# Opening of a hybrid scan kernel: the step sizes spread by TensorE and the decays kept in PSUM

## What was changed

In the opening alone, `delta` no longer goes through DRAM. TensorE multiplies `delta` by 0/1 matrices (`to_rows`, made by ScalarE from the identity in buffers that are free then) and so spreads each group over the states, two matmuls of 512 columns a group, into three PSUM banks (`pd`, `pm`, `pu`) by turns. ScalarE reads them there and writes the decays to PSUM as well (two pairs of banks of `ps`); the scans take their decay operand from PSUM and `dx_rows` from SBUF. `delta * x` still comes through DRAM, but in four buffers (the two of `d_rows` are free now), and the one of group 0 is spread by TensorE too. Beside this: the constants `sel` and those of attention are built later on GpSimd, so that `gn_rstd` comes ahead of them; the matmuls of `x_dbl` and `dt` have a bank for each half; the copy of z stands behind the convolution; and ScalarE runs a small Exp right after the Ln of softplus. The per-slot lists are rewritten as one table per block and engine; for the blocks behind the opening they give the same order as before.

```diff
+OPENING = {
+    "PE": {
+        (0, "turned"): [("x_turn",), ("group_sums",), ("in_proj",), ("x_dbl", 0), ("x_dbl", 1), ("dt", 0), ("dt", 1)],
+        (0, "output"): [("spread_delta", 0), ("spread_delta_x",), ("spread_delta", 1), ("spread_delta", 2)],
+        (1, 0): [step for g in SCAN_GROUPS[3:] for step in (("spread_delta", g), ("y_sum", g - 3))],
+        (1, 1): [("y_sum", g) for g in SCAN_GROUPS[-3:]],
+        (1, "spread"): [("y_norm",), ("y_turn",), ("y_out",)],
+    },
+    "DVE": {
+        (0, "turned"): [("x_turn",), ("group_sums",), ("in_proj",), ("silu",), ("x_dbl", 0), ("x_dbl", 1),
+                        ("dt", 0), ("dt", 1), ("softplus", 0), ("softplus", 1), ("softplus_log",)],
+        (1, 0): [("scan", g) for g in SCAN_GROUPS],
+        (1, "spread"): [("y_copy",), ("y_norm",), ("y_turn",), ("y_out",)],
+    },
+    "ACT": {
+        (0, "turned"): [("in_proj",), ("x_dbl", 0), ("x_dbl", 1), ("softplus", 0), ("softplus", 1),
+                        ("softplus_log",)],
+        (1, 0): [("decays", g) for g in SCAN_GROUPS],
+    },
+    "POOL": {
+        (0, "turned"): [("group_sums",), ("silu",)],
+        (1, 0): [("times_C", g) for g in SCAN_GROUPS],
+        (1, "spread"): [("y_norm",), ("y_out",)],
...
+        to_rows = [buf[0:INNER, :, :].rearrange("p t c -> p (t c)")[:, 0:3 * 128].rearrange("p (g m) -> p g m", g=3)
+                   for buf in (x2, v_tok, v2, hT)]
...
-        def scan_constants(pool, link):
-
-            link(nc.gpsimd.memset(sel[:], 0.0))
+                nc.vector.memset(ps[:, 2, 0:2 * TOKENS:TOKENS], 0.0)
+                nc.vector.memset(ps[:, 3, TOKENS - 1:2 * TOKENS:TOKENS], 0.0)
+        def group_constants(link):
...
-            pool.wait_ge(consts, 1)
+        def scan_constants(pool, link):
+            link(nc.gpsimd.memset(sel[:], 0.0))
...
+            dx_bufs = [buf[:, :] for buf in dx_rows]
+            if opening:
+                dx_bufs += [buf[:, :, :].rearrange("p k l -> p (k l)") for buf in d_rows]
+            ahead = len(dx_bufs)
+            spread_banks = [pd, pm, pu]
+            decay_banks = [ps[:, 2:4, :], ps[:, 0:2, :]]
...
-                        sp.wait_ge(d_done, 1)
-                        sp.dma_start(t["delta"], delta[:, :, :].rearrange("c k l -> c (k l)")
-                                     ).then_inc(d_out, 16)
...
+                        if opening:
+                            sp.wait_ge(dx_out, 16)
+                            for g in range(1, GROUPS):
+                                if g >= ahead:
+                                    sp.wait_ge(scan_done, g - ahead + 1)
+                                sp.dma_start(dx_bufs[g % ahead],
+                                             every_state(t["delta_x"], g)).then_inc(dx_in[g % ahead], 16)
+                        for g in range(GROUPS if not opening else 0):
...
+                        bank = ps[:, half_paths, :] if opening else py
                         if half_paths == 0:
                             pe.wait_ge(xs_done, 1)
-                        else:
+                        elif not opening:
...
+                        bank = (pm, pu)[half_paths] if opening else py
                         if half_paths == 0:
                             pe.wait_ge(xd_copied, 2)
-                        else:
+                        elif not opening:
...
+                    def spread_delta(g):
+                        if g == 0:
+                            pe.wait_ge(to_rows_set, 1)
+                            pe.wait_ge(d_done, 1)
+                        for h in range(2):
+                            n = 2 * g + h
+                            if n >= len(spread_banks):
+                                pe.wait_ge(decay_done, n + 1 - len(spread_banks))
+                            nc.tensor.matmul(spread_banks[n % len(spread_banks)][:, :], to_rows[g // 3][:, g % 3, :],
+                                             flat(delta)[:, 2 * TOKENS * h:2 * TOKENS * (h + 1)],
+                                             start=True, stop=True).then_inc(d_spread, 1)
+                    def spread_delta_x():
+                        pe.wait_ge(dx_done, 1)
+                        for h in range(2):
+                            nc.tensor.matmul(decay_banks[1][:, h, :], to_rows[0][:, 0, :],
+                                             flat(delta_x)[:, 2 * TOKENS * h:2 * TOKENS * (h + 1)],
+                                             start=True, stop=True).then_inc(dx_spread, 1)
...
+                        if not opening:
+                            nc.vector.tensor_copy(z_gate[:, :, :], py[:, TOKENS:TOKENS + TILES * INNER]
+                                                  .rearrange("p (t c) -> p t c", t=TILES)).then_inc(z_copied, 1)
...
+                        if opening:
+                            nc.vector.tensor_copy(z_gate[:, :, :], py[:, TOKENS:TOKENS + TILES * INNER]
+                                                  .rearrange("p (t c) -> p t c", t=TILES)).then_inc(z_copied, 1)
...
-                        dve.wait_ge(silu_e, 2)
+                        dve.wait_ge(silu_e, 1 if opening else 2)
...
+                    def scan_from_psum(g):
+                        if g == 0:
+                            dve.wait_ge(bc_in, 16 * 2)
+                        else:
+                            dve.wait_ge(dx_in[g % ahead], 16 * (g // ahead + (g % ahead > 0)))
+                        dx, decays = dx_bufs[g % ahead], decay_banks[g % 2]
+                        if g >= held:
+                            dve.wait_ge(y_part, g - held + 1)
+                        if g > 0:
+                            link(nc.vector.tensor_tensor(dx, dx, B_rows[:, :], ALU.mult))
+                        for h, both in enumerate((slice(0, 2 * TOKENS), slice(4 * TOKENS - 1, 2 * TOKENS - 1, -1))):
+                            if g == 0:
+                                dve.wait_ge(dx_spread, h + 1)
+                                now = slice(2 * TOKENS * h, 2 * TOKENS * (h + 1))
+                                link(nc.vector.tensor_tensor(dx[:, now], decay_banks[1][:, h, :], B_rows[:, now],
+                                                             ALU.mult))
+                            if g == 0 and h == 1:
+                                nc.vector.memset(ps[:, 0, 0:2 * TOKENS:TOKENS], 0.0)
+                                nc.vector.memset(ps[:, 1, TOKENS - 1:2 * TOKENS:TOKENS], 0.0).then_inc(reset_done, 1)
+                            dve.wait_ge(decay_done, 2 * g + h + 1)
+                            ins = nc.vector.tensor_tensor_scan(
+                                flat(states[g % held])[:, both],
+                                decays[:, h, ::(1, -1)[h]], dx[:, both], 0.0, ALU.mult, ALU.add)
+                        ins.then_inc(scan_done, 1)
                     def scan(g):
+                        if opening:
+                            scan_from_psum(g)
+                            return
...
+                        if opening:
+                            for n, rows_of in enumerate(to_rows):
+                                of_groups = ident[0:INNER, 0:INNER].rearrange("p (c g) -> p g c", g=GROUPS)
+                                ins = nc.scalar.activation(
+                                    rows_of.rearrange("p g (n c) -> p g n c", n=STATE),
+                                    of_groups[:, 3 * n:3 * n + 3, :].unsqueeze(2)
+                                    .to_broadcast([INNER, 3, STATE, PACK]), ACT.Copy)
+                            ins.then_inc(to_rows_set, 1)
+                            sc.wait_ge(conv_done, 1)
+                            nc.scalar.activation(conv_e, conv, ACT.Exp, scale=-1.0).then_inc(silu_e, 1)
...
+                        if opening:
+                            nc.scalar.activation(gn_sq[:, 0:1], half[0:CGROUP, 0:1], ACT.Exp)
...
+                    def decays_in_psum(g):
+                        if g == 0:
+                            sc.wait_ge(rates, 3)
+                        if g == 1:
+                            sc.wait_ge(reset_done, 1)
+                        if g >= 2:
+                            sc.wait_ge(scan_done, g - 1)
+                        for h in range(2):
+                            n = 2 * g + h
+                            sc.wait_ge(d_spread, n + 1)
+                            spread = spread_banks[n % len(spread_banks)]
+                            for k in range(2):
+                                at = g * PATHS + 2 * h + k
+                                rest = slice(TOKENS * k + 1 - h, TOKENS * (k + 1) - h)
+                                ins = nc.scalar.activation(decay_banks[g % 2][:, h, rest], spread[:, rest],
+                                                           ACT.Exp, scale=a_neg[:, at:at + 1])
+                            ins.then_inc(decay_done, 1)
                     def decays(g):
-                        if opening and g == 0:
-                            sc.wait_ge(rates, 3)
```

(313 more changed lines are left out.)

158 lines of the change are left out of this document (45 added, 113 removed).

## The computation

```python
dts = jax.nn.softplus(dts + dt_projs_b[None, :, :, None])        # delta, (B, 4, 96, 256)
As = -jnp.exp(A_logs).reshape(K, DI, N)
def step(h, inp):
    u_t, d_t, B_t, C_t = inp
    dA = jnp.exp(d_t[..., None] * As)                            # the decay
    h = h * dA + (d_t * u_t)[..., None] * B_t[:, :, None, :]
    y = jnp.einsum('bkcn,bkn->bkc', h, C_t)
    return (h, y)
```

## The kernel as it stood

| what | value |
|---|---|
| median of 3 runs | 907.14 us (902.18 to 909.41) |
| profiled execution, its span | 906.1 us, 904.1 us |
| opening: GpSimd's gn_rstd awaited by VectorE, until | 5.27 us, 18.38 us |
| opening: last scan input (delta_x) ready | 51.67 us |
| opening: B_rows and C_rows issued, to landing | 39.47 us and 40.17 us, 7.2 us and 10.9 us |
| opening: d_rows awaited by ScalarE before the first decay | 9.15 us |
| opening: first dx_rows x B_rows begins, last scan ends | 60.74 us, 125.55 us |
| opening: last group sum ends on TensorE | 131.76 us |
| next block begins | about 144.8 us |
| 62 to 125 us: VectorE, GpSimd, TensorE, ScalarE busy of 63 us | 61.85, 34.93, 32.67, 18.71 us |
| 62 to 125 us: granted TensorE clock | 0.79 |

### One profiled run, no edit

How to read it: one execution, slowest core, us unless ns; L and a number is a source line. 1 busy time by engine, 2 the same in 40 slices (tenths; PEclk the granted TensorE clock), 3 DMA queues, 4 the chain that set the end, 5 groups by cost and what they waited for, 6 DMA issues and landing times. The chain is left out here.

```text
span 904.1 us, 8598 instructions
## 1 busy us (share of the span) xinstructions
PE 634.5 (70%) x3104; PEld 422.4 (47%) x3104; DVE 570.0 (63%) x931; ACT 306.4 (34%) x571; POOL 215.5 (24%) x184
## 2 busy tenths in 40 slices
PE   1405556583557768885878788967888878887597
PEld 1201114342322347464534565655446656765486
DVE  3559964666689845775699658675998444533210
ACT  0133303122323204256254232555443234343131
POOL 5215540131234410103244201022343110000100
PEclk9999656575678759787899888888889898999789
DMA  6988810035567100048274000364660000000000
GB/s 151 285 189 197 194 39 9 1 36 130 124 139 180 30 9 1 9 65 209 67 178 115 14 5 0 46 169 108 152 162 9 0 1 1 1 1 9 1 1 9
DMA packets 28623, 68.87 MB, mean 76 GB/s; under 512 B 5152, under 2 KB 12976, under 8 KB 28592
## 3 DMA queue, kind: packets, MB, share of 16 engines
q1 hardware_dynamic: 28592, 68.47, 32.6%
HBM read 60.33 MB, written 3.93 MB: 71 GB/s over the span
## 5 line engine op out<-in xcount | busy, mean ns | idle before, releaser
L1536 POOL TENSOR_TENSOR state<-state,C_rows 128x1024 f32<-128x1024 f32 x42 | 113.3, 2697 | 203.1 <-DVE state L1112 203.1
L1112 DVE TENSOR_TENSOR_SCAN state<-decay,dx_rows 128x512 f32<-128x512 f32 x84 | 127.6, 1559 | 12.7 <-PE py L679 8.9
L679 PE MATMUL py<-state,sel 128*96 128x512 f32 x168 | 100.2, 735 | 46.7 <-POOL state L1536 46.6
L1401 ACT ACTIVATE decay<-d_rows,a_neg 128x255 f32<-128x255 f32 x192 | 81.4, 496 | 132.1 <-DMA d_rows<-delta_dram 96.1
L750 PE MATMUL pd<-w_dn,act 128*128 128x192 f32 x480 | 90.5, 343 | 3.7 <-ACT act L1414 3.7
L1105 DVE TENSOR_TENSOR dx_rows<-dx_rows,B_rows 128x1024 f32<-128x1024 f32 x48 | 74.4, 1551 | 21.4 <-DMA dx_rows<-delta_x_dram 21.4
L750 PEld LDWEIGHTS pd<-w_dn,act 128*128 128x128 f32 x480 | 82.7, 200 | 7.1 <-ACT act L1414 4.6
L679 PEld LDWEIGHTS py<-state,sel 128*96 128x96 f32 x168 | 30.8, 197 | 94.7 <-POOL state L1536 57.8
L734 PE MATMUL pu<-fT,w_up 128*128 128x256 f32 x180 | 61.6, 426 | 12.1 <-ACT act L1414 11.7
L532 PE MATMUL ps<-hT,w_qkv 96*96 96x256 f32 x128 | 44.1, 519 | 33.9 <-DVE hT L1255 33.2
L905 PE MATMUL pm<-probs,v_aug 128*32 128x256 f32 (+1 forms) x384 | 52.2, 397 | 13.8 <-DVE inv_den L1314 8.2
(11 more groups left out here) (230 smaller groups left out, 1151.8 us busy)
## 6 DMA issues: line engine op xcount, KB each, us to landing
d_rows<-delta_dram SPq DMA_DIRECT2D x48, 512.0 KB, 6.6
dx_rows<-delta_x_dram SPq DMA_DIRECT2D x48, 512.0 KB, 5.2
w_dn<-exp_w_dram SPq DMA_DIRECT2D x1, 2304.0 KB
B_rows<-xdbl SPq DMA_DIRECT2D x4, 512.0 KB, 7.0
C_rows<-xdbl SPq DMA_DIRECT2D x4, 512.0 KB, 10.8
w_up<-exp_w_dram SPq DMA_DIRECT2D x1, 1536.0 KB
delta_dram<-delta SPq DMA_DIRECT2D x4, 384.0 KB, 3.0
delta_x_dram<-delta_x SPq DMA_DIRECT2D x4, 384.0 KB, 3.4
```

The lines of the kernel that those rows point to most:

```text
L679: mm = nc.tensor.matmul(py[0:INNER, :], sel[:, first:first + INNER], flat(states[g % held])[:, paths], start=False, stop=(g == GROUPS - 1) ...
L1112: ins = nc.vector.tensor_tensor_scan(flat(states[g % held])[:, both], flat(decay[g % 2])[:, both], dx_rows[g % 2][:, both], 0.0, ALU.mult, ...
L1401: ins = nc.scalar.activation(decay[g % 2][:, k, rest], d_rows[g % 2][:, k, rest], ACT.Exp, scale=a_neg[:, at:at + 1])
L1536: nc.gpsimd.tensor_tensor(now, now, C_rows[:, :], ALU.mult).then_inc(sc_done, 1)
```

## On the chip

New time over old: 0.9663, so faster.

The changed kernel takes 876.23 us, median of 4 runs (869.52 to 878.27), against 905.43 us for the kernel before in the same comparison. The ratio is 0.9663, 95% interval 0.9595 to 0.973: 3.4% faster. The profiled execution took 875.49 us, its span is 873.8 us. The opening ends (the next block issues its first load) at 114.08 us instead of 144.75 us, 30.7 us earlier, and the span is 30.3 us shorter: the blocks behind took 759.7 us after and 759.4 us before, so in these two profiles nothing was given back there.

A forecast was written before the change was run, and what follows sets the result against it. TensorE was taken to bound the opening at 3.9 us a group; 11 groups from about 55 us end scans near 98 us and sums near 102 against 131.76, so 907 - 29 = 878 us; predicted 879 us, range 870 to 893.

The forecast's parts named there:

- VectorE and GpSimd take turns when a VectorE instruction has two SBUF operands, and not when one is in PSUM: Opening's scans: with decays in PSUM they run beside GpSimd, so a group falls from 5.56 to 3.53 us on VectorE.
- TensorE would set the pace at 3.9 us a group: Opening's scan groups: two more 512-column matmuls per group make TensorE's work 2 x 1.96 = 3.92 us at full clock.
- The 1.96 us of a pair of matmuls: Opening, TensorE: full-clock time of two 512-column matmuls, the size of a group sum, counted twice per group.
- A busy TensorE would hold the full clock: Opening: kept that busy, TensorE holds full clock after the first groups, so the pace is 3.9 us.
- The way to a slower kernel: Opening at TensorE half clock: 7.46 us a group, sums to about 143 us, time about 918 us; over 1% slower 0.04.
- Group 0 starts when C_rows land: Opening's start: B_rows and C_rows land at about 51 us, so group 0 starts there instead of at 60.74 us.
- the rows of group 1 at 55 us: Opening's start: the dx_rows of group 1 come at about 55 us.
- The earlier gn_rstd: Opening's start: gn_rstd no longer waits behind sel, about 4.5 us.
- The sum: Opening: 11 groups x 3.9 us end scans near 98 us, group sums near 102 against 131.76; 907 - 29 = 878 us.
- the gain reached the end whole: Tail and later blocks: the same, behind a barrier, so the whole 29 us reach the end.

## Looking back

### Why the prediction was right

The main cause of the 3.4% is that the scans read their decays from PSUM and no longer take turns with GpSimd. With the decays put back in SBUF and everything else left changed, two scans went from 2.34 to 4.36 us, a group from 3.49 to 5.52 us, the opening ended 21.7 us later, and the kernel took 894.06 us instead of 876.23. The other 9 us of the 30.7 us by which the opening got shorter come mostly from its earlier start: the second group, the first of the steady pace, begins at 58.27 us instead of 65.06 us. Which part of the change brings that was not run by itself, except that the earlier gn_rstd does not (below).

- **VectorE and GpSimd take turns when a VectorE instruction has two SBUF operands, and not when one is in PSUM: right.** It was read from one pair of rows in another block, in which the two instructions overlapped for only 0.23 us, so it was thin ground. It held for all 24 scans of the opening (1.196 to 1.224 us each, with or without GpSimd busy beside them). The Trainium skill, "SBUF — State Buffer", section "Who interferes with whom", says the same: two SBUF inputs contend with a GpSimd instruction that reads SBUF, at most one (outside the two-port modes) does not, and issue order decides who blocks. The traces agree on these points. In the changed kernel the product with B_rows starts 0.16 us ahead of GpSimd's and takes 1.20 us while GpSimd's takes 3.25; in the kernel before with its decays in PSUM, where rows came late, the product with B_rows started second and took up to 3.24 us.
- **TensorE would set the pace at 3.9 us a group: wrong, by size.** VectorE sets it, at 3.49 us (33.66 of 34 us busy). The 1.96 us of a pair of matmuls was taken as the price of each pair in a row. But that row also holds the end of the last matmul, which the next one overlaps: queued behind each other, matmuls of 512 columns start 0.86 us apart, and four of them are 3.44 us, under VectorE's 3.49 us. Over 11 groups this made the forecast 4.3 us too long. It is a near thing all the same: TensorE was busy for 31.48 of 34 us. That VectorE is the limit shows in the run with sel built ahead of gn_rstd: TensorE, held up for a few us, then went at 3.44 us a group until it had caught up, and VectorE stayed at 3.50.
- **A busy TensorE would hold the full clock: right for this profile.** The granted clock was 1.00 from 62 to 96 us, the level of 2.4 GHz, against 0.79 in the stage before with its gaps. The way to a slower kernel, 7.46 us a group at the lower level, did not happen; only the first spreads, after idle time, ran at about 2 us instead of 1.02 us each, and what VectorE waited for then was transfers. It is no certainty: with sel built ahead of gn_rstd the clock fell to 0.50 from 66 to 70 us of the same stage, at no cost to VectorE's pace. The price at the lower level, 3.73 us a pair, was read from a pair beside which the profile gives a granted clock of 1.00; the pairs of 3.73 us at 106.86 and 123.41 us of the kernel before stand where it gives 0.50, so the price holds.
- **Group 0 starts when C_rows land: right; the rows of group 1 at 55 us: wrong.** C_rows landed at 52.2 us (forecast 51), but group 1 began at 58.27 us, 3.3 us late. delta*x was ready at 42.8 us, 8.9 us earlier than before, and its write to DRAM then took until about 53.2 us, 10.4 us, behind B_rows, C_rows and the weights on the same queue; issued 4.4 us later, in the run with sel built ahead of gn_rstd, it ended at the same 53.2 us. Before, when the queue had drained further, the same write took about 3.4 us.
- **The earlier gn_rstd (about 4.5 us) was named as a part of the earlier start, though the sum did not use it: it is worth nothing.** With sel built ahead of it again, the opening ended at the same 114.08 us and the kernel took 874.12 us, the same within the spread of the runs. It only shortened work in front of a 9.42 us wait for C_rows.
- **The sum: near, and in part by luck.** Two errors nearly cancel, 4.3 us too long in the pace and 3.3 us too short at the start: the group sums ended at 101.27 us (forecast 102), and the time is 876 us (forecast 879). That the gain reached the end whole held in this pair of profiles, 759.7 us behind the opening against 759.4 before; with two buffers of rows in place of four the same blocks took 752.1 us.

Two parts of the change carry the main cause rather than add to it. With the decays in PSUM alone, on the kernel before, the scans were as fast (2.34 us), but the rows came late for seven groups, at 2.30 us each, a group took 4.97 us, and the kernel took 897.45 us. With TensorE's spread, which halves the row traffic, but two buffers of rows instead of four, a group took 4.61 us and the opening ended 13.5 us later than with four. The faster scans pay in full only with the rows ahead of them, and most of that came with the two buffers that TensorE's spread frees; four buffers with the full row traffic were not run.

### What to carry to other kernels

When a VectorE instruction with two SBUF operands takes longer exactly while GpSimd works, moving one operand to PSUM can remove the wait without changing the work; look for a row that has a PSUM operand beside a busy GpSimd, over most of its length, to see whether it would. Then check that the transfers keep the new pace: here the same step was worth 5.7 us of the opening alone and 21.7 us with the rows ahead. An input made earlier gains nothing when what follows waits for a transfer queued behind others, so find what ends the wait first.

### What the runs showed that was not expected

- Rows that come a little late cost 2.30 us each time, however late they were (0.26 to 2.03 us), about the length of GpSimd's own product (2.34 us). With two buffers of rows, 1.22 us went into waiting for the transfer, and then 1.1 us into the product with B_rows, which had let GpSimd go first and had to wait for it (2.28 us instead of 1.20). With the decays in PSUM alone, rows 0.26 us late cost as much as rows 1.81 us late. A transfer that is nearly in time gains nothing there; it has to be ahead.
- The blocks behind the opening, with the same code, took 752 to 760 us in the profiles of six kernels, so that 13.5 us lost in the opening showed as 5.6 us in the time. No run separates what sets this.
